# Causal attention on eight cores: a new order of TensorE's work with fewer matmuls of zeros, an earlier pair of DMA issues, rotary sums read from PSUM, and a later residual

### What is the reference?

```python
# x: (4, 1024, 128) f32, 16 heads of 8, causal
def layer(x):
    h = layernorm(x)
    qkv = (h @ qkv_w + qkv_b)                      # (4, 1024, 3, 16, 8)
    q, k, v = ...                                  # each (4, 16, 1024, 8)
    q, k = rotary(q), rotary(k)
    scores = where(causal, -inf, q @ k.T * 8**-0.5)
    x = x + softmax(scores) @ v @ out_w + out_b
    h = layernorm(x)
    return x + real(ifft(fft(h) @ complex(w_real, w_imag))) + bias
```

### Which lines change?

The table has 9 matmuls of zeros where it had 15, and the other items stand in a slightly different order. The first rows' DMAs (`rows_to_q(0, 0)`) are issued ahead of the loads of group 2 instead of behind four of them (two of `load_q(2)`, two of `load_k(2, 0)`). In the rotary step the first product stays in PSUM in place of SBUF, and the sum reads it there; waits on TensorE that guarded those banks by `q_read` and `k_read` are now on `q_rotated` and `k_rotated`. One projection (`project_k(1, 1)`) goes ahead of two selections, `q_rows_out(1)` goes ahead of `first_part(1, n)` on ACT, and at the end `residual(0)` goes behind `turn_attention(0)`.

```diff
 TABLE = (
-    "Mv M Mkkk Mv M Mffw Mfw MfR Mw Mwwww Mww MSwwwRS MSSS MS MSwSS MwSS MSS MVVS MSS MSVV MwR MVS MVV MS "
-    "MVS MVS MVS MVS MVS MVR MSV MSV MS MSV MS MSVS MVSTSVVRSSSV TVVSVSSVVVSS SVVSSSVTVVV")
+    "M Mvk Mkk Mv Mf Mf Mf MfR Mww Mww Mw MSSwwRS MSS MS MSSSw MSSS MS MSSS MVVV MS MVVR MV MVV MSS MS "
+    "MVS MVS MVS MVS MVR MS MSV MSV MSV MSV MSVS MSVVSVTRwSVS STVSVSSVVVSS SVVSSSVTVVV")
...
             load_k(1, 1)
-            load_q(2)
-            load_k(2, 0)
             for g, n in SETS:
                 rows_to_q(g, n)
                 if (g, n) == (0, 0):
+                    load_q(2)
+                    load_k(2, 0)
+                if (g, n) == (0, 1):
                     load_k(2, 1)
-                if (g, n) == (0, 1):
                     load_q(3)
                     load_k(3, 0)
                     load_k(3, 1)
...
             select_k(0, 1)
-            pe.wait_ge(q_read, 2)
+            pe.wait_ge(q_rotated, 2)
             select_q(0, 0)
             select_k(0, 2)
+            project_k(1, 1)
             select_q(0, 1)
             select_q(0, 2)
-            project_k(1, 1)
...
                         if n == 1:
-                            pe.wait_ge(k_read, 4)
+                            pe.wait_ge(k_rotated, 4)
...
+            turn_attention(0)
             residual(0)
-            turn_attention(0)
             turn_last(1)
...
             q_rows_out(0)
+            q_rows_out(1)
             for n in range(len(PIECES)):
                 first_part(1, n)
-            q_rows_out(1)
...
                 for j in range(2):
                     dve.wait_ge(k_projected, 2 * half + j + 1)
-                    dve.scalar_tensor_tensor(out=kprod[:, half, j], in0=ps[:, K_BANK[half][j], :],
+                    turned = ps[:, K_BANK[half][j], :]
+                    dve.scalar_tensor_tensor(out=kprod[:, half, 1] if j else turned, in0=turned,
...
-                    dve.tensor_tensor(kprod[:, half, 0, c], kprod[:, half, 0, c], kprod[:, half, 1, c], ALU.add).then_inc(k_rotated, 1)
+                    dve.tensor_tensor(kprod[:, half, 0, c], ps[:, K_BANK[half][0], c], kprod[:, half, 1, c], ALU.add).then_inc(k_rotated, 1)
...
-                return dve.scalar_tensor_tensor(out=qprod[:, j].rearrange("p (t c) -> p t c", t=TILES),
+                out = qprod[:, 1] if j else ps[:, Q_BANK[0], :]
+                return dve.scalar_tensor_tensor(out=out.rearrange("p (t c) -> p t c", t=TILES),
...
-                dve.tensor_tensor(qprod[:, 0, c], qprod[:, 0, c], qprod[:, 1, c], ALU.add).then_inc(q_rotated, 1)
+                dve.tensor_tensor(qprod[:, 0, c], ps[:, Q_BANK[0], c], qprod[:, 1, c], ALU.add).then_inc(q_rotated, 1)
```

### Where does the old version spend its time?

How to read it: one execution, slowest core, us unless ns; L and a number is a source line. 1 busy time by engine, 2 the same in 40 slices (tenths; PEclk the granted TensorE clock), 3 DMA queues, 4 the chain that set the end, 5 groups by cost and what they waited for, 6 DMA issues and landing times.

```text
span 102.6 us, 3047 instructions; the slowest of 8 cores (95.4 to 102.6 us)
## 1 busy us (share of the span) xinstructions
PE 91.0 (89%) x1294; PEld 47.4 (46%) x1294; DVE 66.5 (65%) x133; ACT 60.9 (59%) x114; POOL 16.3 (16%) x37
## 2 busy tenths in 40 slices
PE   5866999999998749999999999998799999999760
PEld 2215222465844114654464643454356556657340
DVE  4975699889899933646859999999970200033641
ACT  5065755776320024764463388978899899993620
POOL 7940064063030520000003000300011000000000
PEclk9999999999999995555599999999999999999999
DMA  0799964952532321132000000000000000000002
GB/s 19 195 264 320 237 108 143 252 163 66 159 108 84 125 70 40 36 114 91 0 0 0 11 0 6 0 11 0 0 6 0 11 6 0 6 0 0 0 18 84
DMA packets 7210, 7.06 MB, mean 69 GB/s; under 512 B 1362, under 2 KB 5650, under 8 KB 7198
## 3 DMA queue, kind: packets, MB, share of 16 engines
q1 hardware_dynamic: 7198, 6.88, 23.9%
HBM read 4.80 MB, written 2.03 MB: 67 GB/s over the span
## 4 chain that ended last, share of the span: by engine, by line
PE 56%; DMA 15%; ACT 10%; SPq 8%; DVE 6%; issue 2%; DVEq 0%; ACTq 0%
PE ps L739 18%; PE ps L712 13%; PE ps L676 7%; ACT pr L961 5%; DMA q_scr<-qparts 4%; DMA xk<-in_x_keys 4%; DMA k_scr<-kparts 3%; DMA q<-rows_out 3%; SPq L439 3%; SPq L433 3%; PE ps L720 3%; PE ps L786 2%; PE ps L564 2%; PE ps L686 2%; PE ps L748 2%
## 5 line engine op out<-in xcount | busy, mean ns | idle before, releaser
L1098 DVE TENSOR_REDUCE negm<-ps 128x2 f32<-128x1024 f32 (+7 forms) x60 | 44.1, 793 | 10.3 <-PE ps L686 5.7
L961 ACT ACTIVATE pr<-ps 128x512 f32<-128x512 f32 (+1 forms) x58 | 37.7, 708 | 17.8 <-PE ps L720 17.1
L676 PE MATMUL ps<-kb,q 64*64 64x512 bf16 (+7 forms) x192 | 23.3, 365 | 0.0
L712 PE MATMUL ps<-q,kb 51*64 51x512 bf16 (+15 forms) x256 | 19.6, 316 | 3.3 <-DMA q<-rows_out 2.1
L739 PE MATMUL ps<-pr,vpad 128*32 128x256 f32 (+3 forms) x384 | 21.5, 342 | 0.2 <-ACT oraw L951 0.2
L712 PEld LDWEIGHTS ps<-q,kb 51*64 51x64 bf16 (+1 forms) x256 | 8.1, 114 | 11.9 <-issue 5.3
L739 PEld LDWEIGHTS ps<-pr,vpad 128*32 128x32 f32 x384 | 9.3, 111 | 6.8 <-issue 3.0
L676 PEld LDWEIGHTS ps<-kb,q 64*64 64x64 bf16 (+1 forms) x192 | 8.4, 113 | 6.4 <-issue 3.3
L720 PE MATMUL ps<-mq,mk 64*64 64x128 bf16 (+1 forms) x144 | 11.1, 224 | 0.0
L1111 DVE RECIPROCAL rden<-ps 128x16 f32<-128x16 f32 (+1 forms) x5 | 1.2, 238 | 14.7 <-PE ps L748 12.5
L686 PE MATMUL ps<-mk,mq 64*64 64x128 bf16 x128 | 10.7, 234 | 0.0
(11 more groups left out here) (92 smaller groups left out, 91.5 us busy)
## 6 DMA issues: line engine op xcount, KB each, us to landing
kb<-k_scr SPq DMA_DIRECT2D x12, 96.0 KB
rope<-in_rope SPq DMA_DIRECT2D x2, 512.0 KB, 7.1
k_scr<-kparts SPq DMA_DIRECT2D x2, 288.0 KB, 4.5
q<-q_scr SPq DMA_DIRECT2D x6, 96.0 KB
xk<-in_x_keys SPq DMA_DIRECT2D x2, 256.0 KB, 3.8
late<-in_late SPq DMA_DIRECT2D x1, 384.0 KB, 4.4
k_scr<-kparts SPq DMA_DIRECT2D x2, 192.0 KB, 3.0
q_scr<-qparts SPq DMA_DIRECT2D x1, 288.0 KB, 3.2
```

The source lines that it names most:

```text
L676: mm = pe.matmul(ps[j * QB:(j + 1) * QB, b, at % BANK:at % BANK + n], q[HALF_AT[r], 2 * g + j, x * QB:(x + 1) * QB], kb[HALF_AT[r], c // H ...
L712: mm = pe.matmul(ps[keys, bank, col:col + (TILES - kt) * QB], kb[at, kt // HT, 2 * g + j, k0:k0 + QB], q[at, 2 * g + j, kt * QB:], start=( ...
L961: act.activation(pr[:, at:at + len(banks), :], ps[:, bank:bank + len(banks), :], ACT.Exp, scale=SCALE).then_inc(s_read, len(banks))
L1098: ins = dve.tensor_reduce(most, scores, AX_X, ALU.max, negate=True)
```

### How long did it take before?

| | |
|---|---|
| time, median of 3 runs | 106.61 us (104.13 to 106.86) |
| profiled execution, its own time | 104.35 us |
| span of its slowest core (core 1) | 102.6 us |
| spans of cores 0 to 7 | 95.4, 102.6, 95.5, 96.7, 96.9, 96.1, 95.7, 102.3 us |
| granted TensorE clock of cores 0 to 7 | 0.990, 0.933, 0.998, 0.990, 0.991, 0.990, 0.994, 0.923 |
| busy on core 1: PE, DVE, ACT, POOL | 91.0, 66.5, 60.9, 16.3 us |

### What happened to the run time?

Run time went down by 8.3%.

| | before | after |
|---|---|---|
| time, median | 105.62 us (104.13 to 106.86) | 95.97 us (95.08 to 96.59) |
| ratio after to before | | 0.917, 95% interval 0.901 to 0.932 |
| span of the slowest core in the profile | 102.6 us | 94.6 us |
| median span of the cores that kept their clock in it | 95.9 us | 93.75 us |
| granted clock, lowest of 8 cores | 0.923 | 0.987 |

The row of before holds a fourth run, of 104.62 us. The ratio compares the means of the fast executions alone (104.13 and 104.62 us before; 96.36, 95.08 and 95.57 us after), where the medians give 0.909. In the larger sets of runs under the experiments, the times of before follow the slowest of the cores that fall to the half clock (spans from 102.2 to 106.9 us), not their number: 106.77 us with seven fallen cores, 108.68 us with three.

A forecast was written before the change was run, and what follows sets the result against it. Cores 1 and 7, at half clock behind a late DMA, set the time. An undisturbed core's 96.9 us less the savings gave about 94.3 us span, 96 us with 1.75 us; likeliest 97.6 us allowing for clock falls, range 95.2 to 103.8.

The forecast's parts named there:

- TensorE's wait of 1.05 to 2.12 us ahead of the first turned scores: Before the first turned scores: rows issued some 2.8 us earlier land ahead of TensorE's need, taking off 1.05 to 2.12 us.
- the fall to half clock on the slowest cores: Cores 1 and 7, behind the wait for the rows: expected to go once the rows' DMAs are issued first.
- The price of the half clock: Most of the distance of about 6 us between cores 1 and 7 and the other six.
- such a case: One core still falls to half clock after the change: about 102 us.
- The likeliest time, 97.6 us: Whole kernel: set above the 96 us, as not every core was believed to keep its clock in each run.
- the sum under it: Undisturbed core: 96.9 less 0.8, 1.05 to 2.1 and 0.2 is about 94.3 us span; with 1.75 us, 96 us.
- the new table: Six matmuls of zeros fewer, mostly standing in waits for DVE: brings little by itself, no term in the sum.
- The 1.6 us on top: Between 96 us and the likeliest 97.6 us: allowance for cores losing their clock and earlier times above the profiled one.
- The PSUM operand: Rotary sums of q beside GpSimd, 1.62 us for two: an operand in PSUM should bring about 0.8 us.
- at the head of everything: Place given to the rotary sums of q, where their saving of about 0.8 us was expected to count.
- The residual's move: End of the kernel: worth 0 to 0.3 us.
- The feared other side: Fewer matmuls of zeros between 27 and 36 us: clock falls earlier on more cores, 109 us; chance of slower 0.07.

### Why was the prediction right, and which of its terms were off?

**The main cause: TensorE stood still for a late DMA, and its clock fell to half behind that wait.** The forecast was that the first rows' DMAs, put ahead of group 2's loads and so issued 2.8 us earlier, would take away TensorE's wait of 1.05 to 2.12 us ahead of the first turned scores, and with it the fall to half clock on the slowest cores. Both came: on core 1 the DMAs were issued 3.0 us earlier (31.21 in place of 34.20 us) and the turned scores began without a wait at 34.39 us. The kernel went from 105.62 to 95.97 us (ratio 0.917, 0.901 to 0.932); with nothing but that order of DMAs changed in the kernel before, it took 97.02 us beside 107.08 us on the same chip, and with that order alone put back into the kernel after, 105.33 us. Counted by the span of one core in one run, 29 of 56 fell to the half clock in the kernel before, none of 32 with the order alone changed, and 31 of 40 with it put back.

**That the clock, and not the late rows, was the larger part, had only been argued, and is now shown.** With eight more matmuls of zeros in the wait, the rows as late as ever, the kernel took 99.3 us, and none of 32 core spans fell. So on a chip where before takes 107.08 us, 7.8 us are the half clock, 2.3 us the lateness of the rows, and about 1 us (from 97.02 us to the 95.97 and 95.76 us of the kernel after in two other sets of runs) everything else in the change. TensorE's records show the two levels: 1.00 is 2.4 GHz, 0.50 is 1.2 GHz. In the profile of before core 1 fell at about 38 us and came back after 51 us, core 7 after 52 us. Core 1 (window, its length, busy us of PE, PEld, DVE, ACT, POOL, granted clock, DMA share, GB/s):

```profile
50.00:51.00 1.00, 1.00 (x14) 0.53 (x16) 0.94 (x2) 0.00 (x1) 0.00 (x0) 0.50 0.00 0
51.00:52.00 1.00, 1.00 (x17) 0.18 (x10) 0.35 (x1) 0.00 (x0) 0.00 (x0) 0.64 0.00 0
```

**The price of the half clock was set too low.** The forecast took about 6 us for it, from cores at 102.3 and 102.6 us beside 95.4 to 96.9 us in one profile. Over seven runs of the kernel before the fallen cores had a median of 103.3 us, the others 96.7 us: 6.6 us; in a later set of six runs 104.15 and 96.1 us, 8.0 us. The time is that of the slowest of eight, and three or more cores fell in 12 of these 13 executions, so it cost 7.8 us. In the kernel after the one fallen core was 9.1 us above the highest of the others (102.7 beside 93.6), and the run took 104.46 us, where about 102 us had been forecast for such a case.

**The likeliest time, 97.6 us, was too high; the sum under it met the time, in part by luck.** The sum gave 94.3 us of span and 96 us of time; measured were 94.6 us for the slowest core and 95.97 us. But its errors cancel. It started from 96.9 us, where cores of before with the full clock reach 97.5 us; it took 1.05 to 2.1 us for the late rows, whose removal alone brought the median span of such cores from 96.7 to 94.6 us, 2.1 us, the upper end; the sums read from PSUM were 0.3 us too large in it; and the new table, counted as nothing, may be worth 0.4 us. The 1.6 us on top were put there for cores that might still fall. One in 64 core spans of the kernel after does, which makes one execution of eight 104.46 us and hardly moves the median.

**The PSUM operand was worth less than forecast.** The forecast gave 0.8 us to the rotary sums of q, read from PSUM, and put them at the head of everything. The two sums of q went from 1.61 to 0.76 us, as the sums of k had suggested. Of these 0.85 us, 0.5 us reached DVE's first maximum (9.61 to 9.10 us from the first rotary product), since the maximum then waits 0.39 us for TensorE. So "at the head of everything" did not hold: TensorE's work took over as the limit. With the sums back in SBUF the three runs without a fallen core took 96.14, 96.35 and 97.43 us, beside 95.97 and 95.76 us of the kernel after. Another 0.25 us of the way there comes from the rest of the change in this stretch: 9.85 us in the kernel before, 9.61 us with the sums alone put back. It is not the table, as with the old one in the kernel after the stretch takes 9.02 to 9.11 us. Which other part was not tried by itself; the projection of k that goes ahead of two selections also does away with the wait of 0.33 us between DVE's two products of k.

Beside this, the Trainium skill says ("SBUF — State Buffer", section "SBUF: two separate sides") that a VectorE operation with two SBUF inputs and a GpSimd operation that reads SBUF exclude one another on a shared pair of ports. The trace agrees: a sum took about 0.80 us from SBUF with GpSimd's subtractions beside it, 0.38 us with an operand in PSUM in the same place, and 0.38 us from SBUF in a stretch without GpSimd's.

**The residual's move was worth nothing that shows, at the low end of its 0 to 0.3 us.** The change puts the residual's matmuls behind the turning of the attention. On core 5 the first of this pair starts 1.55 us ahead of the output projection in the kernel before (85.78 to 87.33 us), and 1.71 us ahead of it in the kernel after (84.07 to 85.78). This is read from two traces and was not run by itself.

**The new table, with six matmuls of zeros fewer, brought little, as forecast, but not shown to be nothing**: with the old table in the kernel after, 96.18 us beside 95.76 us of the kernel after without its one run with a fallen core, a difference of 0.4 us within the spread of the runs. The feared other side, a clock that falls earlier for want of the zeros, did not come either: TensorE showed 1.00 from 26 to 36 us on all eight cores of the kernel after, and the one kernel with the new table and a long wait took 105.33 us, no more than before. Its share of fallen core spans was higher, though (31 of 40 beside 29 of 56), so whether fewer zeros make a fall likelier once there is a wait is not settled.

**What stays open** is which wait makes the clock fall. In the one profile of before 1.63 us was enough while 2.26 us on another core was not, and 29 of 56 core spans fell under the same program. The Trainium skill says ("TensorE: Matmul & The Clock Gate", section "Part 1: The HAM clock gate (the "warmup" mystery)") that the gate's window of observation is free-running and not started by the kernel, so that a transition moves from run to run. These runs fit with that, and do not test it.

### What carries over to other kernels?

When some cores of a kernel are several us slower than the rest with the same program, compare their granted clocks, find the stretch where they part, and look at what TensorE waited for right ahead of it: a wait of 1 to 2.3 us for a small DMA behind bulk loads in the same queue cost 10 us here. Issue the small DMA that the next stage waits for ahead of loads that are needed later; if the wait can't be removed, matmuls of zeros in it bought 7.8 of the 10 us. And to see whether a wait costs by itself or by what it triggers, keep the wait and take away the trigger.

### What did the runs show of the hardware that was not expected?

- Whether the clock falls behind such a wait differs from core to core and from run to run of one program: 29 of 56 core spans of the kernel before fell on one chip, 24 of 48 in a later set, and from one to seven of the eight cores in a single execution.
- Matmuls of zeros are enough to hold the clock: with eight of them, 1.90 us, in the wait, none of 32 core spans fell (1.00 from 34 to 54 us on all eight cores of the profile), where 29 of 56 fell without them.
- The other order of DMAs does not rule the fall out: one core span in 64 of the kernel after, and one in 32 with the sums in SBUF, fell to a mean clock of 0.898, and those runs took over 8 us more. They were not traced, so neither the place of the fall nor TensorE's waits in them are known.
- A fp32 sum of 128x256 on VectorE beside GpSimd took 0.80 us with both operands in SBUF, 0.38 us with one in PSUM.
